# Each expert as two 512-token products in two PSUM banks, in place of two 256-token halves in one bank each

### What does this kernel compute?

```python
for e in range(NUM_EXPERTS):                       # 8 experts, top 2 of each token
    m = (eid == e)[:, None]
    xe = jnp.where(m, routed_in, 0.0)
    h = jax.nn.silu(xe @ w1[e]) * (xe @ w3[e])     # gate, up
    out_routed = out_routed + jnp.where(m, h @ w2[e], 0.0)
hs = jax.nn.silu(xt @ w1s[0]) * (xt @ w3s[0])      # the shared expert
out = hs @ w2s[0]
```

```python
sim = jnp.einsum('bqhd,bkhd->bqhk', state, k)
att = jax.nn.softmax(BETA * sim, axis=-1)
state = jnp.einsum('bqhk,bkhd->bqhd', att, v)
```

### What was edited?

Each expert is now `m_gu` (gate, all 512 tokens, one side bank) and `m_up` (up, all 512 tokens, another side bank). The tanh is written into `hid`, and both VectorE steps work in place there; the `th` buffers and ScalarE's wait on them are gone. The gate bank is free after VectorE's first step and the up bank after its second, where one bank had been held through both. The first down product waits for all tokens of the last expert. In the exp, the wait on `pv_done` now stands behind the wait on `st_ready`. `SHIFT` is empty. The diff, cut to its core:

```diff
-                ends[bank] = pos + (name == "ffn_y") + (UP_BEHIND if name == "m_gu" else max(LAG[e].get(name, 0) for e in ("act", "dve")))
+                ends[bank] = pos + (name == "ffn_y") + max(LAG[e].get(name, 0) for e in ("act", "dve"))
...
     for e in range(EX):
-        t.at(units + 2 * unit * e - 2, "m_xe", b, k, e, 
-             behind=(("m_gu", b, k, e - 2, 1), 0.8) if e >= 2 else (("m_gt", b, k), 3.5))
-        for h in range(2):
-            t.at(units + unit * (2 * e + h) + 0.5, "m_gu", b, k, e, h,
-                 behind=(("m_xe", b, k, e), 1.2) if h == 0 else (("m_gu", b, k, e, 0), 0.4))
-            t.at(units + unit * (2 * e + h) + 0.5 + UP_BEHIND, "m_up", b, k, e, h, behind=(("m_gu", b, k, e, h), UP_BEHIND))
-    last = ("m_gu", b, k, NE, 1), 2.2
+        t.at(units + 2 * unit * e - 2, "m_xe", b, k, e,
+             behind=(("m_up", b, k, e - 2), 0.8) if e >= 2 else (("m_gt", b, k), 3.5))
+        t.at(units + 2 * unit * e + 0.5, "m_gu", b, k, e, behind=(("m_xe", b, k, e), 1.2))
+        t.at(units + unit * (2 * e + 1) + 0.5, "m_up", b, k, e, behind=(("m_gu", b, k, e), 0.9))
+    last = ("m_up", b, k, NE), 2.2
...
-            def m_gu(n, b, k, e, h):
-                run, key = run_no(b, k), ("m_gu", b, k, e, h)
-                if h == 0:
-                    pe.wait_ge(sem["m_xe"], EX * run + e + 1)
-                bank = take_side(key)
-                source = xe[(EX * run + e) % 2][:, HALF * h:HALF * (h + 1)]
-                for i in range(2):
-                    ins = nc.tensor.matmul(bank[:, HALF * i:HALF * (i + 1)], w13_sb[:, e, i, :], source,
-                                           start=True, stop=True)
+            def expert(key, e, i):
+                run = run_no(key[1], key[2])
+                ins = nc.tensor.matmul(take_side(key), w13_sb[:, e, i, :], xe[(EX * run + e) % 2][:], start=True, stop=True)
                 ins.then_inc(full_signal(key), 1)
+
+            def m_gu(n, b, k, e):
+                pe.wait_ge(sem["m_xe"], n + 1)
+                expert(("m_gu", b, k, e), e, 0)
+
+            def m_up(n, b, k, e):
+                expert(("m_up", b, k, e), e, 1)
 
             def m_down(n, b, k, tc, part):
                 key = ("m_down", b, k, tc, 0)
                 if part == 0:
-                    pe.wait_ge(*read(("m_gu", b, k, NE, tc // 2)))
+                    pe.wait_ge(*read(("m_up", b, k, NE)))
...
             def st(n, kind, b, g, i):
                 quad = n // 2
+                j = 2 * (n % 2)
+                act.wait_ge(sem["st_ready"], 2 * (n + 1))
                 if n % 2 == 0 and quad >= QUADS:
                     act.wait_ge(sem["pv_done"], quad - QUADS + 1)
-                j = 2 * (n % 2)
-                act.wait_ge(sem["st_ready"], 2 * (n + 1))
                 nc.scalar.activation(probs[:, quad % QUADS, j:j + 2, :], ps[:, B_ST:B_ST + 2, :],
...
-            def m_gu(n, b, k, e, h):
-                key = ("m_gu", b, k, e, h)
+            def m_gu(n, b, k, e):
+                key = ("m_gu", b, k, e)
                 act.wait_ge(*filled(key))
-                if n >= 2:
-                    act.wait_ge(*read(gu_of[n - 2]))
-                nc.scalar.activation(th[n % 2][:], side_bank(key)[:, 0:HALF], ACT.Tanh,
-                                     scale=0.5).then_inc(sem["m_tanh"], 1)
+                nc.scalar.activation(hid[:, e, :], side_bank(key), ACT.Tanh, scale=0.5).then_inc(sem["m_tanh"], 1)
...
-            def m_gu(n, b, k, e, h):
-                key = ("m_gu", b, k, e, h)
+            def m_gu(n, b, k, e):
+                key = ("m_gu", b, k, e)
                 dve.wait_ge(sem["m_tanh"], n + 1)
-                nc.vector.scalar_tensor_tensor(out=th[n % 2][:], in0=th[n % 2][:], scalar=1.0, in1=side_bank(key)[:, 0:HALF],
-                                               op0=ALU.add, op1=ALU.mult).then_inc(sem["m_gated_part"], 1)
-
-            def m_up(n, b, k, e, h):
-                key = ("m_gu", b, k, e, h)
-                dve.wait_ge(sem["m_gated_part"], n + 1)
-                nc.vector.tensor_tensor(hid[:, e, HALF * h:HALF * (h + 1)], side_bank(key)[:, HALF:S], th[n % 2][:],
+                nc.vector.scalar_tensor_tensor(out=hid[:, e, :], in0=hid[:, e, :], scalar=1.0, in1=side_bank(key),
+                                               op0=ALU.add, op1=ALU.mult).then_inc(read_signal(key), 1)
+
+            def m_up(n, b, k, e):
+                key = ("m_up", b, k, e)
+                dve.wait_ge(*read(("m_gu", b, k, e)))
+                dve.wait_ge(*filled(key))
+                nc.vector.tensor_tensor(hid[:, e, :], side_bank(key), hid[:, e, :],
                                         ALU.mult).then_inc(read_signal(key), 1)
...
                 if n >= 2:
-                    pool.wait_ge(*filled(gu_of[2 * n - 3]))
+                    pool.wait_ge(*filled(up_of[n - 2]))
                 nc.gpsimd.tensor_tensor(xe[n % 2][:], xT_m[run % 2][:], G[:, e * S:(e + 1) * S],
                                         ALU.mult).then_inc(sem["m_xe"], 1)
```

More of the change, by code:

```diff
@@ L49 @@
 PV_AT = 3.6
-UP_BEHIND = 2.2
 DIVIDE_AT, STATE_AT = 11.2, 12.9
@@ L78 @@
 USE = {**{n: 1024 for n in "ffn_xt p0_xt p1_xt o_t m_xt p0_op p1_op turn warm".split()}, "ffn_y": 2048, "o_y": 2048,
-       "p0_qkv": 1536, "p1_qkv": 1536, "m_gu": 2048, "m_down": 2304, "fold": 1536, "st": 256, "sm": 256, "pv": 2048}
+       "p0_qkv": 1536, "p1_qkv": 1536, "m_gu": 2048, "m_up": 2048, "m_down": 2304, "fold": 1536, "st": 256, "sm": 256, "pv": 2048}
 COST = {**{n: 0.25 for n in "ffn_xt p0_xt p1_xt o_t m_xt p0_op p1_op turn m_gt m_logits".split()},
-        "ffn_y": 0.48, "o_y": 0.48, "p0_qkv": 0.36, "p1_qkv": 0.36, "m_gu": 0.47, "m_down": 0.28, "warm": 0.22,
+        "ffn_y": 0.48, "o_y": 0.48, "p0_qkv": 0.36, "p1_qkv": 0.36, "m_gu": 0.47, "m_up": 0.47, "m_down": 0.28, "warm": 0.22,
         "fold": 0.7, "st": 0.22, "sm": 0.0, "pv": 0.48}
@@ L87 @@
 PROJECTED = {"ffn_y": "xT_a", "p0_qkv": "xT_a", "p1_qkv": "xT_b", "o_y": "xT_b"}
-FILLERS, PATIENCE = ('m_gu', 'm_down'), 3.5
+FILLERS, PATIENCE = ('m_gu', 'm_up', 'm_down'), 3.5
 FOLD_AT = (-50, -48, -35.5, -34, 8, 11, 14, 17, 20, 23)
 MASKS_AT = 26
-SIDE_EVENTS = frozenset("ffn_xt ffn_y p0_xt p0_qkv p0_op turn o_t o_y m_xt m_logits m_gt m_gu m_down "
+SIDE_EVENTS = frozenset("ffn_xt ffn_y p0_xt p0_qkv p0_op turn o_t o_y m_xt m_logits m_gt m_gu m_up m_down "
                         "p1_xt p1_qkv p1_op fold".split())
@@ L99 @@
     "dve": {**{n: HOP for n in "sm ffn_y p0_qkv p1_qkv turn o_y m_logits m_down m_probs fold".split()},
-            "m_gu": 1.6, "turn": 1.4, "p1_qkv": 0.8, "sm": 0.6, "uts": 0.4, "p0_qkv": 1.0, "ffn_y": 1.0, "ffn_rest": 1.0, "state": 0.0, "o_y": 0.8, "divide": 0.0, "mx": 0.0},
+            "m_gu": 1.6, "m_up": 0.8, "turn": 1.4, "p1_qkv": 0.8, "sm": 0.6, "uts": 0.4, "p0_qkv": 1.0, "ffn_y": 1.0, "ffn_rest": 1.0, "state": 0.0, "o_y": 0.8, "divide": 0.0, "mx": 0.0},
     "pool": {**{n: HOP for n in "ffn_aggr p0_aggr p1_aggr m_aggr p0_sums p0_hi p1_hi m_pick state".split()},
@@ L105 @@
 }
+SHIFT = {}
 class Timeline:
@@ L118, in at @@
             self.behind[(name,) + args] = behind
+        for key in ((name,) + args[1:], name):
+            pos += SHIFT.get(key, 0)
         self.marks.append((pos, len(self.marks), name, args))
@@ L396, in build @@
         xe = [sb(f"xe{i}", [P, S]) for i in range(2)]
-        th = [sb(f"th{i}", [P, HALF]) for i in range(2)]
         hid = sb("hid", [P, EX, S])
@@ L445, in build @@
                                "p1_var p1_r p1_res p1_hi p1_lo v_moved "
-                               "zeroed prep m_var m_r m_shifted m_exped m_indexed m_gated m_ranked summed gates_out m_xe m_tanh m_gated_part")
+                               "zeroed prep m_var m_r m_shifted m_exped m_indexed m_gated m_ranked summed gates_out m_xe m_tanh")
         o_part = (sem["o0_part"], sem["o1_part"])
@@ L508, in build @@
                 last[PROJECTED[name]] = (name,) + args
-        gu_of = {no[key]: key for key in use if key[0] == "m_gu"}
+        up_of = {no[key]: key for key in use if key[0] == "m_up"}
         def play(engine, steps):
@@ L776, in _ @@
             play("pe", dict(warm=warm, fold=fold, ffn_xt=ffn_xt, ffn_y=ffn_y, p0_xt=p0_xt, p0_qkv=p0_qkv, p0_op=p0_op, st=st, pv=pv, turn=turn,
-                      sm=sm, o_t=o_t, o_y=o_y, m_xt=m_xt, m_logits=m_logits, m_gt=m_gt, m_gu=m_gu, m_down=m_down, p1_xt=p1_xt, p1_qkv=p1_qkv, p1_op=p1_op))
+                      sm=sm, o_t=o_t, o_y=o_y, m_xt=m_xt, m_logits=m_logits, m_gt=m_gt, m_gu=m_gu, m_up=m_up, m_down=m_down, p1_xt=p1_xt, p1_qkv=p1_qkv, p1_op=p1_op))
         @block.scalar
```

### What did one profiled run look like?

How to read it: one execution, slowest core, us unless ns; L and a number is a source line. 1 busy time by engine, 2 the same in 40 slices (tenths; PEclk the granted TensorE clock), 3 DMA queues, 4 the chain that set the end, 5 groups by cost and what they waited for, 6 DMA issues and landing times.

```text
span 3426.4 us, 55286 instructions
## 1 busy us (share of the span) xinstructions
PE 3175.1 (93%) x19942; PEld 1644.0 (48%) x19942; DVE 2362.2 (69%) x5153; ACT 2078.6 (61%) x2689; POOL 1273.0 (37%) x2419
## 2 busy tenths in 40 slices
PE   6898998999999999999999999999999999999899
PEld 3444444444444444454444445444444544445557
DVE  3655675867678686767868676776867677676573
ACT  3564656666666666666666666666666666665442
POOL 3324242342535334243533434352343435223321
PEclk8999999999999999999999999999999999999999
DMA  1000000001110100111011011100101111000111
GB/s 43 4 29 4 32 1 29 12 29 35 33 35 29 32 16 24 35 32 35 30 32 34 6 35 33 35 31 31 35 5 36 32 35 32 33 29 5 61 34 35
DMA packets 81501, 96.88 MB, mean 28 GB/s; under 512 B 50544, under 2 KB 68400, under 8 KB 81104
## 3 DMA queue, kind: packets, MB, share of 16 engines
q1 hardware_dynamic: 81232, 93.35, 8.5%
HBM read 82.76 MB, written 4.78 MB: 26 GB/s over the span
## 4 chain that ended last, share of the span: by engine, by line
PE 58%; DVE 16%; ACT 15%; POOL 5%; issue 5%; ACTq 0%; DMA 0%; DVEq 0%; SPq 0%; POOLq 0%
PE ps L689 15%; PE ps L706 14%; ACT probs L820 13%; PE ps L771 8%; DVE negmax L1072 7%; PE ps L761 7%; PE ps L589 6%; PE ps L726 4%; PE ps L654 2%; PE ps L595 2%; PE ps L584 2%; DVE hid L1141 1%; DVE th L1135 1%; DVE X L951 1%; DVE uts L1039 1%
## 5 line engine op out<-in xcount | busy, mean ns | idle before, releaser
L820 ACT ACTIVATE probs<-ps 128x1024 f32<-128x1024 f32 x1536 | 1574.5, 1025 | 962.8 <-PE ps L689 948.1
L1072 DVE TENSOR_REDUCE negmax<-ps 128x2 f32<-128x1024 f32 x1024 | 1251.3, 1222 | 452.8 <-PE ps L726 439.0
L689 PE MATMUL ps<-qT,kT 32*128 32x512 f32 x3072 | 776.2, 500 | 118.4 <-ACT probs L820 70.3
L706 PE MATMUL ps<-probs,v 128*32 128x512 f32 x6144 | 833.5, 615 | 0.0
L1310 POOL TENSOR_TENSOR xe<-xT_m,G 128x512 f32<-128x512 f32 x288 | 367.3, 1278 | 902.6 <-PE ps L761 856.3
L761 PE MATMUL ps<-xe,w_sb 128*128 128x256 f32 x2304 | 648.6, 406 | 13.5 <-DVE hid L1141 8.9
L689 PEld LDWEIGHTS ps<-qT,kT 32*128 32x128 f32 x3072 | 288.6, 183 | 764.0 <-ACT probs L820 527.2
L726 PE MATMUL ps<-kT,qT 32*128 32x512 f32 x2048 | 516.8, 499 | 33.2 <-DVE negmax L1072 31.3
L761 PEld LDWEIGHTS ps<-xe,w_sb 128*128 128x128 f32 x2304 | 395.0, 190 | 183.5 <-issue 129.7
L1135 DVE SCALAR_TENSOR_TENSOR th<-th,ps 128x256 f32<-128x256 f32 x576 | 236.7, 411 | 189.4 <-ACT th L850 182.1
L850 ACT ACTIVATE th<-ps 128x256 f32<-128x256 f32 x576 | 221.6, 385 | 151.8 <-PE ps L761 138.2
(11 more groups left out here) (171 smaller groups left out, 2673.9 us busy)
## 6 DMA issues: line engine op xcount, KB each, us to landing
G<-gates_dram SPq DMA_DIRECT2D x96, 768.0 KB, 6.3
maxrow<-negmaxT SPq DMA_DIRECT2D x512, 2.0 KB
v<-v_tok SPq DMA_DIRECT2D x256, 18.0 KB, 1.9
X<-in_x SPq DMA_DIRECT2D x16, 256.0 KB, 2.9
out<-X SPq DMA_DIRECT2D x16, 256.0 KB, 2.3
w_sb<-in_w SPq DMA_DIRECT2D x1, 1152.0 KB, 7.5
w_sb<-in_w SPq DMA_DIRECT2D x1, 576.0 KB, 9.2
gates_dram<-gT SPq DMA_DIRECT2D x32, 18.0 KB
```

What stands on the lines that cost most here:

```text
L689: nc.tensor.matmul(ps[:, B_ST + h, :], kT[a][rows, g * S + kc * P:g * S + (kc + 1) * P], qT[a][rows, g * S:(g + 1) * S], start=True, stop= ...
L706: ins = nc.tensor.matmul(ps[ROWS * j:ROWS * (j + 1), B_UT, :], v[:, at:at + ROWS], probs[:, n % QUADS, j, :], start=(kc == 0), stop=(kc == ...
L820: nc.scalar.activation(probs[:, quad % QUADS, j:j + 2, :], ps[:, B_ST:B_ST + 2, :], ACT.Exp).then_inc(sem["exp_done"], 1)
L1072: nc.vector.tensor_reduce(negative[:, tc, 2 * half:2 * half + 2], ps[:, B_SM:B_SM + 2, :], AX_X, ALU.max, negate=True).then_inc(sem["sm_re ...
```

### What were the times without the change?

| What | Value |
|---|---|
| Time, median of 3 runs | 3412.48 us (3412.02 to 3414.17) |
| Span of the profiled execution | 3426.4 us |
| Busy: TensorE products | 3175.1 us (93%) |
| Busy: VectorE | 2362.2 us (69%) |
| Busy: ScalarE | 2078.6 us (61%) |
| Busy: GpSimd | 1273.0 us (37%) |
| Granted TensorE clock, 1000 to 2000 us | 1.00 of full speed |
| Gate and up products, PE L761 | 2304 records, mean 406 ns |
| Tanh 128x256, ACT L850 | 576, mean 385 ns |
| Gate step 128x256, DVE L1135 | 576, mean 411 ns |
| Up step 128x256, DVE L1141 | 576, mean 422 ns |
| Copy 128x512 from a side bank, ACT L785 (800 to 2000 us) | mean 592 ns |
| Reduce 128x1024, DVE L1072 | 1024, mean 1222 ns |

### What was expected?

It took TensorE to bound the kernel where the experts run, busy 93% of the span. Savings near 25, 5 and 10 us, less about 7 us, came to near 33 us: 3380 us predicted, range 3345 to 3412 us.

### Did it help?

Run time went up by 0.68%.

The changed kernel took 3435.68 us (median of 5 runs, 3433.56 to 3459.34) where the kernel before took 3414.17 us (median of 5, 3412.02 to 3426.38). The ratio is 1.0068, with a 95% interval from 1.0045 to 1.0090: it is slower by 0.68%, about 23 us. The profiled execution of the kernel before was the longest of its five, so the two spans (3426.4 and 3431.8 us) differ by less than the medians.

A forecast was written before the change was run, and what follows sets the result against it.

The forecast's parts named there:

- Full products save 0.18 us for each expert on TensorE, 25 us net: Expert products on TensorE: an expert takes about 1.94 us, not 2.12; 52 us for 288 experts, near 25 us counted.
- ScalarE and VectorE need 0.4 us less for each expert, 5 us: Expert steps: tanh from 2 x 385 to about 592 ns, VectorE's two from 1.67 to about 1.4 us; 5 us counted.
- The swapped waits save 10 us: Exp's two waits: swap saves 0.07 us for 768 exps, a third on the chain, halved for doubt; 10 us saved.
- Coarser steps cost 7 us: Experts: the last drains whole before the down products, and one holds two side banks; about 7 us lost.
- The strongest way to the other side: TensorE waits 0.25 us for a side bank at each expert: 72 us cost, about 3445 us; chance of slower 0.10.

### Why was the prediction wrong?

It forecast 3380 us and faster; the kernel became slower by 0.68%, and the time lies outside the range. Point by point:

- **Full products save 0.18 us for each expert on TensorE, 25 us net: wrong, and the largest step.** From four records of 256 columns in 1.06 us and four of 384 in 1.49 us it read a fixed part of some 50 ns in each record. It belongs to the whole run: the drain of its last product, about 0.2 us. Two records of 512 columns took 1.05 us, and at the end of the program, back to back, 1.88 us for four of 512 against 1.89 us for eight of 256. TensorE's expert products were busy for 649.2 us after the change and 648.6 us before it: the gain was nothing. With only the products cut in halves again, the changed kernel stayed at 1.0060 of the time before (1.0035 to 1.0084), against 1.0068 with whole ones, so halving 2304 weight loads brought nothing that the runs can show either. A longer run gives the test: 18 records of 128 columns took 2.21 us in the chain, 123 ns each for 107 ns of columns by the same slope, which leaves no 50 ns.
- **ScalarE and VectorE need 0.4 us less for each expert, 5 us: sizes right, the gain in the total only likely.** The tanh took 598 ns (592 forecast), the two VectorE steps 2 x 679 ns (about 1.4 us forecast). With these steps cut in two again the changed kernel was at 1.0111 of the time before (1.0080 to 1.0142), 0.4% worse than with wide ones (1.0068, 1.0045 to 1.0090); the intervals just overlap.
- **The swapped waits save 10 us: right.** The exp of an even number started 0.067 us after its scores where it had started 0.125 us after, and with the swap alone the kernel was 8.5 us faster (ratio 0.9975, 0.9964 to 0.9987).
- **Coarser steps cost 7 us: a like number by luck.** The end of the program grew by 6.8 us, from 59.9 to 66.7 us behind the last exp, mostly because the plan put more identity products between the last experts: with 96 of their records left out it was 60.2 us. But the stretch from the 1440th to the last exp became 6.3 us shorter, so that from the 1440th exp to the end the two traces took 378.1 and 378.7 us.
- **The strongest way to the other side was a wait for a side bank at each expert: the right side, the wrong mechanism.** Over the program TensorE waited 10.6 us for VectorE's expert steps, whose ends free the side banks, where it had waited 24.7 us, and its idle time went down from 251 to 238 us (span less busy time). What was missing is the clock.

**The kernel gained nothing because the products' saving did not exist, and it became slower because TensorE's granted clock fell to 1.2 GHz more often: at two places of each sequence, in ten sequences, 10 times in place of 2.** A sequence is one of the 16 inputs, 96 exps long. Ten of them took 1983.5 us before and 1998.4 us after, and 8 more falls at about 1.5 us each make 12 of the 14.9 us.

At the first place VectorE ranks experts ahead of the row-maximum reduce that TensorE waits for. Before the change TensorE stood still there for 0.39 us (a bank) and 0.62 us (the reduce); after it, for 1.1 us in one piece, and the products behind it ran at half clock in 6 of ten sequences, where they had in 1. With VectorE's ranking moved behind that reduce, and every other engine's order kept, the stall was 0.18 us, no sequence had the fall there, and the changed kernel went from 1.0068 to 0.9990 of the time before (0.9977 to 1.0003), 27 us. Part of this is a stall that the kernel before had too, and the same move in the kernel before was not run. With the ranking's first step made twice in the kernel before, its stall grew from 0.62 to 1.02 us, 5 of ten sequences had the fall, and it took 1.0103 of its time (1.0065 to 1.0141). So idle time of TensorE at this place brings the fall there.

The Trainium skill's page "TensorE: Matmul & The Clock Gate", section "HAM oscillation — how this bites in real kernels", tells of a kernel whose clock falls behind each wait for a DMA, waits of about 3 to 5 us. This case's trace agrees that the clock falls behind a wait, and differs in its length: a stall of 1.1 us for VectorE was enough in 6 of ten sequences. The eight products with the values took 1.94 us behind it where they take 1.07 us, and a fall cost about 1.5 us in all.

Three things stay open. At the second place the kernel before had one stall of 1.45 us and 1 fall in ten sequences, and the changed kernel stalls of 0.92 and 0.87 us and 4 falls; no run tells why. The runs do not tell whether the length of one stall counts or all idle time close by. And with the expert steps of ScalarE and VectorE cut in two, a stall of the same 1.12 us brought the fall in all ten sequences.

The sum closes only in part. The two traces are 5.4 us apart, where the medians are 21.5 us apart. Up to the 384th exp the changed kernel is 9.8 us ahead, the ten sequences lose 14.9 us, and from there to the end the two are level. Within its five runs the changed kernel took about 2.3 us more for each 0.001 of mean clock. Its mean clock was 0.977; beside the experiments the kernel before had 0.984 and 0.985. As an estimate from these figures, the clock is some 15 to 18 us of the 23 us lost.

### What carries over to other kernels?

Before crediting a wider product with saved overhead, divide a long run of records by its number; a short run carries the drain of its last product once, and that looks like a fixed part of each. In a kernel where TensorE is busy nine tenths of the time, do not add up its idle time only: look at how long the records behind each stall of about 1 us last. When a change removes a wait ahead of a slower engine, ask where TensorE meets that engine next, and move work on that engine that nobody waits for behind what TensorE waits for.

### What did the runs show that was not expected?

- At one place of each sequence, otherwise nearly all busy, the clock fell behind a stall of 1.0 to 1.1 us in 4 to 8 of ten sequences in five kernels and in all ten in a sixth; behind pieces of 0.39, 0.23 and 0.62 us, with products between them, in 1 of ten in two kernels; and behind 0.18 us in none. At another place of the kernel before, a stall of 1.45 us went with 1 fall in ten.
- Time follows the mean clock from run to run. The five runs of the changed kernel took 3433.56 us at 0.981 and 3433.66 us at 0.980, 3435.68 us at 0.979, 3443.70 us at 0.977 and 3459.34 us at 0.970.
- The order of two waits ahead of one instruction mattered: with the late one last, the exp started 0.058 us later than with the late one first.
